# First edge stage of a two-layer graph network: 13 product blocks, and the sum of a tile by node as two matmuls of 64 weight columns by 320 instead of four of 32 by 160

**Profiler page.** How to read it: one execution, slowest core, us unless ns; L and a number is a source line. 1 busy time by engine, 2 the same in 40 slices (tenths; PEclk the granted TensorE clock), 3 DMA queues, 4 the chain that set the end, 5 groups by cost and what they waited for, 6 DMA issues and landing times. The chain is left out here.

```text
span 7656.7 us, 104276 instructions
## 1 busy us (share of the span) xinstructions
PE 4959.2 (65%) x26714; PEld 3107.6 (41%) x26714; DVE 3471.2 (45%) x10031; ACT 982.4 (13%) x2167; POOL 4954.5 (65%) x3605
## 2 busy tenths in 40 slices
PE   5577777777777777777555555454555554348888
PEld 3233333333333333355445444454444544312222
DVE  5344544445444455554222222232223222258998
ACT  1000000000000000043111111111111111110000
POOL 0455555555555555502888888888888888739998
PEclk9878888888788887866666777766666667669999
DMA  3233333333333333345878877877877787678886
GB/s 146 73 81 83 81 81 83 80 82 81 81 83 82 82 82 82 82 144 159 158 157 157 158 156 156 158 154 156 157 158 155 156 158 154 131 268 271 286 282 229
DMA packets 797069, 1065.32 MB, mean 139 GB/s; under 512 B 238536, under 2 KB 602010, under 8 KB 794636
## 3 DMA queue, kind: packets, MB, share of 16 engines
q1 hardware_dynamic: 428868, 745.71, 32.6%
q0 software_dynamic: 313808, 281.85, 23.9%
q10 hardware_dynamic: 54338, 37.12, 1.6%
HBM read 819.33 MB, written 244.92 MB: 139 GB/s over the span
## 5 line engine op out<-in xcount | busy, mean ns | idle before, releaser
L1115 POOL DMA_INDIRECT r_table<-e_sum,e_rows x1616 | 2554.1, 1581 | 549.8 <-issue 367.2
L522 POOL DMA_INDIRECT e_g<-h_table,e_src x1616 | 1608.1, 995 | 1427.0 <-DVE e_pr L95 963.8
L1157 PE MATMUL e_pM<-e_yw,e_oh 128*128 128x160 f32 x3232 | 877.3, 442 | 1480.8 <-DVE e_oh L1186 1440.6
L95 DVE TENSOR_TENSOR e_pr<-e_pW,e_g 128x128 f32<-128x128 f32 (+1 forms) x4848 | 1052.3, 293 | 1503.9 <-remote 1342.7
L613 PE MATMUL e_pS<-e_pr,e_st 128*32 128x160 f32 x12928 | 1040.1, 339 | 729.0 <-issue 726.4
L1157 PEld LDWEIGHTS e_pM<-e_yw,e_oh 128*128 128x128 f32 x3232 | 745.4, 293 | 1591.0 <-DVE e_oh L1186 1432.7
L613 PEld LDWEIGHTS e_pS<-e_pr,e_st 128*32 128x32 f32 x12928 | 527.3, 118 | 1361.5 <-issue 1330.3
L1199 DVE TENSOR_TENSOR e_cand<-e_sum,e_limit 128x32 f32<-128x32 f32 x404 | 78.2, 193 | 1994.8 <-ACT e_sum L1144 1959.8
L601 PE MATMUL e_pW<-e_fc,e_hid 128*128 128x448 f32 x1616 | 815.7, 634 | 7.1 <-issue 7.1
L1167 PE MATMUL e_pE<-e_ms,e_same 128*128 128x168 f32 x3232 | 804.2, 415 | 4.7 <-ACT e_ms L1135 4.7
L1167 PEld LDWEIGHTS e_pE<-e_ms,e_same 128*128 128x128 f32 x3232 | 762.1, 284 | 5.0 <-ACT e_ms L1135 5.0
(11 more groups left out here) (167 smaller groups left out, 4089.9 us busy)
## 6 DMA issues: line engine op xcount, KB each, us to landing
e_rel<-rel_row SPq DMA_DIRECT2D x202, 512.0 KB
e_srow<-in_src_row SPq DMA_DIRECT2D x202, 512.0 KB
e_attr<-in_attr_row SPq DMA_DIRECT2D x202, 500.0 KB
u_rep<-x_table SPq DMA_DIRECT2D x112, 672.0 KB
u_rep<-a_table SPq DMA_DIRECT2D x112, 672.0 KB
e_es<-in_es SPq DMA_DIRECT2D x202, 256.0 KB
u_rep<-x_table SPq DMA_DIRECT2D x112, 448.0 KB
t_table<-e_w ACTq DMA_DIRECT2D x404, 80.0 KB
```

The lines of the kernel that those rows point to most:

```text
L95: mult = lambda o, a, b: nc.vector.tensor_tensor(o, a, b, ALU.mult)
L522: nc.gpsimd.indirect_dma_start(G[:, 2 * k + g, t, :], None, scratch["H0"], bass.IndirectOffsetOnAxis(ap=src[:, k, tile:tile + 1], axis=0)) ...
L1115: nc.gpsimd.indirect_dma_start(scratch["R"][m % 5 if m < 15 else 5], bass.IndirectOffsetOnAxis(ap=rows[:, 2 * k + g, t:t + 1], axis=0), SU ...
L1157: last = nc.tensor.matmul(pM[g][:, t // 2, D * (t % 2):D * (t % 2) + D], OH[:, g, P * t:P * t + P], YW[:, k, g, :], start=True, stop=True)
```

**Starting point.**

| what | us |
|---|---|
| median of 3 executions without a profile | 6698.22 (6687.18 to 6709.45) |
| span of the profiled execution | 7656.7 |
| PE busy in it | 4959.2 (65%) |
| POOL busy in it | 4954.5 (65%) |
| DVE busy in it | 3471.2 (45%) |
| ACT busy in it | 982.4 (13%) |

**Computes.**

```python
h = maximum(layernorm(x), 0)
h_s, h_v = s @ lin1_ws * a / 8, einsum(v, lin1_wv) * a / sqrt(32)
w = silu(edge_scalars @ fc_w1 / 8) @ fc_w2 / 8            # 224 per edge
w1, w2, w3, w4, w5 = split(w, [64, 128, 160, 192])
es, ev = h_s[src], h_v[src]
e0, e1 = edge_attr[:, :1], edge_attr[:, 1:4]
m_s1 = w1 * es * e0
m_s2 = w4 * einsum('eci,ei->ec', ev, e1) / sqrt(3)
m_v1 = (w2 * es)[:, :, None] * e1[:, None, :]
m_v2 = w3[:, :, None] * ev * e0[:, :, None]
m_v3 = w5[:, :, None] * cross(ev, e1) / sqrt(2)
agg = segment_sum([m_s1, m_s2, m_v1, m_v2, m_v3], dst) / 4
# then agg @ lin2, the gates, the residual, and a second layer
```

**Patch.** The products of a tile have 13 blocks in another order, so that two components of the edge attribute can share ten neighbouring (or evenly spaced) blocks. The sum of a tile is two matmuls: weights of 64 columns (the one-hots of two components side by side) by 320 moving columns, each into 64 partitions of a PSUM tile of 320 columns. Half of what they write is used. The carry matmul, the copy by ScalarE and the store to T have 320 columns instead of 160 (T has rows of 1280 values, was 640; the clear and the read leave out the ends and take 1056 values of each, was 640). The products of two tiles take one VectorE instruction over both and one for each tile, in place of six. The host orders the components of the edge attribute (1, 2, 3, 0) for this stage. `general_edges` is a branch that these inputs don't take.

```diff
--- before.py
+++ after.py
@@ -27,26 +27,27 @@
 EIT = HALVES // 2
 GROUPS = 2 * HALVES
 EPAD = HALVES * HT * P
-ATTR = 5 * V
-TROW = 4 * ATTR
-
-
-
-PRODUCTS = 14 * V
-TAKEN = ((9, 1), (2, 1), (0, 2), (0, 1))
-W5, W4, W2 = (0, 3, 6), (5, 8, 1), (2, 4)
-
-
-def taken(row, c):
-
-    start, step = TAKEN[c]
-    return blocks(row, V * start, V * step, 5, V)
+SPAN = 10 * V
+TROW = 4 * SPAN
+UNUSED = 2 * V
+USED = 3 * SPAN + 5 * V - UNUSED
+
+
+
+PRODUCTS = 13 * V
+ORDER = (1, 2, 3, 0)
+W3, W1, W4, W2, W5 = 0, 3, 5, 8, 10
+
+
+def taken(row, pair):
+
+    return row[:, 3 * V:13 * V] if pair == 0 else blocks(row, 0, 7 * V, 2, 5 * V)
 
 
 def column(c, block):
 
-    start, step = TAKEN[c]
-    return ATTR * c + V * ((block - start) // step)
+    r = ORDER.index(c)
+    return SPAN * r + V * (block - (3, 3, 2, 0)[r]) - UNUSED
 YROW = 5 * D
 EPS = 1e-5
 
@@ -85,20 +86,23 @@
                    ap=[lanes, [step * unit, count], [unit, size]])
 
 
+def spread(ap, first, *dims):
+
+    lanes, (unit, _) = ap.ap[0], ap.ap[-1]
+    return bass.AP(tensor=ap.tensor, offset=ap.offset + first * unit, ap=[lanes] + [[step * unit, count] for step, count in dims])
+
+
 def edge_products(nc, out, w, g):
 
     n = out.shape[1]
-    comps = lambda ap: ap.rearrange("p n (i c) -> p n i c", c=V)
-    rows = out[:, :, 0:9 * V].rearrange("p n (i z c) -> p n i z c", i=3, z=3)
-    v = comps(g[:, :, S:D])
-    weight = lambda k, count: w[:, :, 2 * S + V * k:2 * S + V * k + V].unsqueeze(2).to_broadcast([P, n, count, V])
     mult = lambda o, a, b: nc.vector.tensor_tensor(o, a, b, ALU.mult)
-    mult(out[:, :, 9 * V:11 * V], w[:, :, 0:S], g[:, :, 0:S])
-    mult(out[:, :, 2 * V:6 * V].rearrange("p n (h z c) -> p n h z c", h=2, z=2)[:, :, :, 0, :], comps(w[:, :, S:2 * S]), comps(g[:, :, 0:S]))
-    mult(comps(out[:, :, 11 * V:14 * V]), weight(0, 3), v)
-    mult(rows[:, :, :, 0, :], weight(2, 3), v)
-    mult(rows[:, :, 1:3, 2, :], weight(1, 2), v[:, :, 0:2, :])
-    return mult(rows[:, :, 0, 1, :], w[:, :, 2 * S + V:2 * S + 2 * V], v[:, :, 2, :])
+    tile = lambda ap: ap.ap[1][0] // ap.ap[-1][0]
+    mult(spread(out, V * W1, (tile(out), n), (5 * V, 2), (1, S)), spread(w, 0, (tile(w), n), (S, 2), (1, S)),
+         spread(g, 0, (tile(g), n), (0, 2), (1, S)))
+    for t in range(n):
+        last = mult(spread(out[:, t, :], 0, (5 * V, 3), (V, 3), (1, V)), spread(w[:, t, :], 2 * S, (V, 3), (0, 3), (1, V)),
+                    spread(g[:, t, :], S, (0, 3), (V, 3), (1, V)))
+    return last
 
 
 def phase_sems(nc, ctx, prefix=""):
@@ -174,7 +178,7 @@
         ident = sb("n1_ident", [P, P])
         ws = sb("n1_ws", [S, 96 + S])
         wv = sb("n1_wv", [96, 192])
-        zero = sb("n1_zero", [P, 4 * TROW])
+        zero = sb("n1_zero", [P, 4 * USED])
         pT = [ctx.enter_context(nc.psum_tensor(f"n1_pT{k}", [P, 2, P], FP32)) for k in range(2)]
         pO = [ctx.enter_context(nc.psum_tensor(f"n1_pO{k}", [P, 352], FP32)) for k in range(2)]
         x0_in, x_in, a_in, w_in = sem("n1_x0_in"), sem("n1_x_in"), sem("n1_a_in"), sem("n1_w_in")
@@ -220,11 +224,11 @@
             for b in range(0, ROWS // P - 4 + 1, 4):
 
                 pool.wait_ge(h_ready, b // 8 + 1)
-                pool.dma_start(table[:, b:b + 4, :], zero[:, 0:4 * TROW].rearrange("p (b d) -> p b d", b=4)).then_inc(cleared, 16)
+                pool.dma_start(table[:, b:b + 4, UNUSED:UNUSED + USED], zero[:, 0:4 * USED].rearrange("p (b d) -> p b d", b=4)).then_inc(cleared, 16)
                 n += 1
             rest = ROWS // P % 4
-            pool.dma_start(table[:, ROWS // P - rest:ROWS // P, :],
-                           zero[:, 0:rest * TROW].rearrange("p (b d) -> p b d", b=rest)).then_inc(cleared, 16)
+            pool.dma_start(table[:, ROWS // P - rest:ROWS // P, UNUSED:UNUSED + USED],
+                           zero[:, 0:rest * USED].rearrange("p (b d) -> p b d", b=rest)).then_inc(cleared, 16)
             pool.dma_start(scratch["H0"][NPAD:ROWS, :], zero[:, 0:D]).then_inc(cleared, 16)
             pool.dma_start(scratch["Y"][NPAD:ROWS, :], zero[:, 0:YROW]).then_inc(cleared, 16)
             pool.wait_ge(cleared, 16 * (n + 3))
@@ -433,13 +437,13 @@
         EQ = sb("e1_eq", [P, RING, GT, WIN])
         ST = sb("e1_st", [P, RING, GT, 4, WIN])
         PR = sb("e1_pr", [P, HT, PRODUCTS])
-        W = sb("e1_w", [P, 2, ATTR])
+        W = sb("e1_w", [P, 2, SPAN])
         nodes = sb("e1_nodes", [P, WIN])
         fc1 = sb("e1_fc1", [P, P])
         fc2 = sb("e1_fc2", [P, 448])
         pH = pb("e1_pH", [P, GT * P])
         pW = [pb(f"e1_pW{k}", [P, 448]) for k in range(GT)]
-        pS = [pb(f"e1_pS{k}", [P, ATTR]) for k in range(2)]
+        pS = [pb(f"e1_pS{k}", [P, SPAN]) for k in range(2)]
         w_in, w_zeroed, w_scaled, nodes_set = sem("e1_w_in"), sem("e1_w_zeroed"), sem("e1_w_scaled"), sem("e1_nodes_set")
         src_in = [sem(f"e1_src_in{k}") for k in range(2)]
         rel_in = [sem(f"e1_rel_in{k}") for k in range(2)]
@@ -480,7 +484,7 @@
                 wait_from(sp, st_ready, 2 * h - 2)
                 sp.dma_start(rel[:, k, :], scratch["rel_col"][:, bass.ds(HT * h, HT)]).then_inc(rel_in[k], 16)
                 sp.dma_start(attr[:, k, :, :].rearrange("p t c -> p (t c)"),
-                             io["attr_col"][bass.ds(h, 1), :, :].rearrange("h p t -> (h p) t")).then_inc(attr_in[k], 16)
+                             io["attr_win"][bass.ds(h, 1), :, :].rearrange("h p t -> (h p) t")).then_inc(attr_in[k], 16)
                 sp.dma_start(delta[:, k, :], scratch["delta"][:, bass.ds(2 * h, 2)]).then_inc(delta_in[k], 16)
 
             def run():
@@ -609,9 +613,10 @@
                     if t % 2 == 0:
                         pe.wait_ge(pr_ready, GT * q + t + 2)
                     pr = PR[:, GT * g + t, :]
-                    for c in range(4):
-                        last = nc.tensor.matmul(pS[g][WIN * c:WIN * c + WIN, :], ST[:, 2 * k + g, t, c, :],
-                                                taken(pr, c),
+                    for pair in range(2):
+                        last = nc.tensor.matmul(pS[g][2 * WIN * pair:2 * WIN * pair + 2 * WIN, :],
+                                                ST[:, 2 * k + g, t, 2 * pair:2 * pair + 2, :].rearrange("p c j -> p (c j)"),
+                                                taken(pr, pair),
                                                 start=(t == 0), stop=False, skip_group_check=True)
 
                 pe.wait_ge(cy_ready, q + 1)
@@ -700,7 +705,7 @@
         eps = sb("n2_eps", [P, 1])
         a = sb("n2_a", [P, TILES])
         ident = sb("n2_ident", [P, P])
-        TT = sb("n2_t", [P, NSUB, TROW])
+        TT = sb("n2_t", [P, NSUB, USED])
         AG = sb("n2_ag", [P, 2, 480])
         AT = sb("n2_at", [P, 2, 4, P])
         l2s = sb("n2_l2s", [96, 96])
@@ -747,7 +752,7 @@
                     if not (isinstance(i, int) and i == 0):
                         sp.wait_ge(combined, (i - 1) * NSUB + u + 1)
                         sp.wait_ge(copied, (i - 1) * NSUB + u + 1)
-                    sp.dma_start(TT[:, u, :], t_rows[:, bass.ds(i * NSUB + u, 1), :].rearrange("p o d -> p (o d)")).then_inc(t_in[u], 16)
+                    sp.dma_start(TT[:, u, :], t_rows[:, bass.ds(i * NSUB + u, 1), UNUSED:UNUSED + USED].rearrange("p o d -> p (o d)")).then_inc(t_in[u], 16)
 
             tables(0, range(2))
             sp.dma_start(a[:, :], io["node_attr"].rearrange("(p t) o -> p (t o)", t=TILES)).then_inc(a_in, 16)
@@ -807,11 +812,12 @@
                 t_loaded(act, i, u)
 
                 wait_from(act, turned, before(i, u))
-                nc.scalar.activation(AG[:, k, 0:S], TT[:, u, 0:S], ACT.Copy)
+                row = TT[:, u, :]
+                nc.scalar.activation(AG[:, k, 0:S], row[:, column(0, W1):column(0, W1) + S], ACT.Copy)
                 for x in range(3):
-                    first, step = column(1 + x, W2[0]), column(1 + x, W2[1]) - column(1 + x, W2[0])
-                    nc.scalar.activation(blocks(AG[:, k, :], 96 + P * x, V, 2, V), blocks(TT[:, u, :], first, step, 2, V), ACT.Copy)
-                nc.scalar.activation(blocks(AG[:, k, :], 160, 128, 3, V), blocks(TT[:, u, :], S, V, 3, V),
+                    first = column(1 + x, W2)
+                    nc.scalar.activation(AG[:, k, 96 + P * x:96 + P * x + S], row[:, first:first + S], ACT.Copy)
+                nc.scalar.activation(blocks(AG[:, k, :], 160, 128, 3, V), blocks(row, column(0, W3), V, 3, V),
                                      ACT.Copy).then_inc(copied, 1)
 
             def transposed(i, u):
@@ -927,13 +933,13 @@
                 row = TT[:, u, :]
 
                 part = lambda c, block: row[:, column(c, block):column(c, block) + V]
-                nc.vector.tensor_tensor(AG[:, k, S:96], part(1, W4[0]), part(2, W4[1]), ALU.add).then_inc(dot_ready, 1)
+                nc.vector.tensor_tensor(AG[:, k, S:96], part(1, W4), part(2, W4 + 1), ALU.add).then_inc(dot_ready, 1)
                 for x in range(3):
```

(15 more changed lines are left out.)

**Forecast.** The prediction took GpSimd's gathers to pace the first edge stage, with TensorE rising level to 5.0 us a group. 6698 us plus 40 for two equal engines and 5 for T gave 6743, predicted as 6740 us, range 6640 to 6890.

**Outcome.** The kernel needs nearly the same time, 0.43% more.

| | us |
|---|---|
| before, median of 16 executions | 6696.48 (6655.38 to 6709.45) |
| after, median of 16 executions | 6721.3 (6699.52 to 6759.07) |
| ratio | 1.0043, 95% interval 1.0026 to 1.0061 |
| span of the profiled execution of after | 6735.8 |

The change costs about 25 us, 17 to 41 us by the interval. Single executions of either kernel spread over more than that (54 us before, 60 us after), so one profile can't show it. The page of after shows a first edge stage with PE at 9 tenths and at full clock. It ends in the 14th of 40 slices of 168 us.

The account below looks back on a forecast made before the run.

Parts of the forecast that it names:

- the long gaps ahead of the sums: First edge stage: 506.9 us of PE idle before the sums in the profile of before, taken for an effect of profiling.
- 5.14 us a group: First edge stage without profiling: 404 x 7.51 - 958.5 = 2076 us, or 5.14 us for each group of four tiles.
- The strongest rival: First edge stage: starved instruction supply, partly there unprofiled; fewer instructions save 0.4 us a group, 6536 us; faster overall 0.23.
- 16 passes of 320 columns: Sums of a group on TensorE: 8 x 0.29 = 2.3 us when overlapped two at a time, 1.1 us more than before.
- all of TensorE's work: TensorE's group in the edge stage: from 3.63 us to 5.0 us, with 1.1 us for sums and 0.28 us for carry.
- GpSimd still sets the pace: First edge stage: four gathers of 0.95 us, each 0.30 us behind the last, take 5.0 us a group; TensorE has slack.
- The tail in which two halves of 64 columns don't overlap: Sums on TensorE: 16 x 0.29 = 4.6 us a group, total near 7500 us; no chance of its own, slower overall 0.53.
- the price of 0.1 us a group: First edge stage: charge for GpSimd and TensorE at the same pace with in-order waits, 404 x 0.1 = 40 us.
- The clearing and reading of T: T's rows: 1056 instead of 640 values cleared and read, mostly hidden behind other work, charged 5 us.

**Why the prediction was right in its time and wrong in its cause.**

The forecast was 6743 us by its sum and 6740 us as predicted; 6721.3 us was measured, +25 us against a forecast of about +45. That a loss of this size came is in part luck: the sum charged it to TensorE, and what was measured came from elsewhere.

**The main cause** of the measured loss is that the first edge stage takes longer: its last store was issued at 2330.5 us in the profile of the whole kernel after, and at 2291.1 us in that of the kernel before with all behind this stage cut away. Of these 39 us, 27.5 are gathers of GpSimd that take longer, most of them because they start while VectorE makes the one-hots, and 12 are a backlog of stores to T at the end of the stage. These two shares are read from traces. In the whole kernel no run took the loss away: with the stores halved the end was 11 us shorter, but the gathers were 16.5 us longer, and the time was 6717 us.

**The gaps in the profile of before.** The prediction took the long gaps ahead of the sums for an effect of profiling, and read 5.14 us a group. That held. With all behind the first edge stage cut away, the kernel before showed 5.09 us a group in a profile without those gaps, and its profiled span of 2297.0 us was its time without a profile (2299.18 us). The strongest rival, instruction supply that is starved without the profiler too, falls with it. The whole kernel agrees: the 2291.1 us of that cut up to its last store and the 4381.0 us behind this store in the profile of the whole kernel add up to 6672 us, 24 us under the measured median and inside the spread of its executions (6655 to 6709 us). Why one profile of the same instructions has the gaps and another has none stays open.

**The work on TensorE.** The prediction put 16 passes of 320 columns, two at a time, at 2.3 us for each group, and all of TensorE's work at 5.0 us. The trace of after shows the sums at 2.31 us from start to start. GpSimd still sets the pace, as the prediction had it: its gathers follow each other with the same idle time as before, 492 us in all. The tail in which two halves of 64 columns don't overlap, 4.6 us a group for the sums, didn't come. The Trainium skill says in "TensorEngine Tiling (Array Packing)", Key Properties, that different tiles can execute loads and matmuls in parallel; the trace agrees for tiles of 64 columns, since a pass of 448 columns takes 0.40 us, so that 16 of 320 one after the other would take about 4.6 us, and they took 2.31 us.

**The step that failed** is the price of 0.1 us a group, 40 us in all, for two engines at the same pace, and the silence on ScalarE's stores. With TensorE brought to the same load in the kernel before, by matmuls that nothing reads, the cut kernel took 2307 us in place of 2299: 8 us, and its trace has 7 of them as longer gathers. What the change cost came from two other places, both in the first edge stage.

**First, the stores to T, which the prediction didn't price.** They go one after the other, and the copy of a later sum waits for them. Twice the bytes made the step from copy to copy 1.08 us longer: 3.77 to 4.85 us at the end of the stage, where no gather runs. Under load the copies of after came every 5.15 us, and all their idle time was put down to a store. So a chain with some 1.3 us of slack in a group of 5.09 us had none, and fell behind. With only the stores doubled in the kernel before, cut behind this stage, it took 68 us more, and in its trace the gathers waited 56 us more for products. With the stores of after halved the cut took 40 us less (2316 in place of 2356 us): the end of the stage fell from 29 to 13.5 us, and 14 us of idle time between gathers went. In the whole kernel after that idle time was 492.3 us, as in the cut of before (492.4), so there the stores show in the end alone. On such waits the Trainium skill says in "DMA: Bandwidth & Descriptors", Anatomy of one DMA, that a transfer has a fixed cost of about 2 us, most of it the confirmation of the write, for transfers that GpSimd issues. No run here isolates that part. The growth is measured: 1.07 us from issue to the next copy for 80 KB more.

**Second, gathers that start while VectorE makes the one-hots.** GpSimd's gather then waits for the rest of that 0.69 us instruction. The instruction didn't change; how early in it gathers start did. In the cuts the mean gather is 967 ns before and 984 ns after, and 17 ns x 1616 gathers are 27 us. Gathers that start inside this instruction took 26 us on top before and 54 after (47.5 in the whole kernel after). Which part of the change moved them isn't shown: TensorE's load, fewer and wider VectorE instructions and the copy of 320 columns all changed the timing, and only the first was tried alone. Cutting the one-hots into four instructions in the cut of after with halved stores took off 30 us more (2316 to 2286 us), and the sum of the gathers' lengths fell by 34 us. It was tried neither in the kernel before, where this instruction costs gathers 26 us too, nor in the whole kernel. The Trainium skill says in "SBUF — State Buffer", SBUF: two separate sides, that a VectorE instruction with two SBUF inputs, against a GpSimd instruction that reads SBUF, and that GpSimd instruction shut each other out of a shared pair of ports: whichever starts first has it for its whole length. The trace agrees on the gathers, which read their indices from SBUF: a gather is longer by what is left of the instruction less 0.13 us, one that started first isn't, and one that starts inside a product, which has one input in PSUM, isn't either. It doesn't show the other half, that VectorE waits for a gather: one-hots that start while a gather runs take 0.69 us too.

**The size.** In the whole kernel's trace the gathers of after took 2082.3 us and the end of the stage 23.3 us, 27 and 12 us more than in the cut of before: 39 us, inside the interval of 17 to 41 us but above the measured 25. The two causes don't add up in a fixed way. The whole kernel with half-size stores took 6717 us, almost as much as after: its end of stage was 12.6 us, but its gathers had moved to 994 ns. Why they moved there and not in the cut stays open. And the second node stage took 291 us at a mean granted clock of 0.58 in the kernel after cut behind it, and 319 us at 0.50 all through in the whole kernel after, so a whole execution varies by as much as the change costs. The clearing and reading of T, 5 us in the prediction, didn't show: the first gather starts at 225.0 us before and 224.9 us after, and the node stage took 290 and 291 us in the cut kernels.

In the kernels cut behind the first edge stage the loss is larger, 57 us. Stores of 160 KB in place of 80 KB cost 40 of them there, and gathers that take 19 us longer are about all of the other 17. The whole kernel doesn't repeat this split.

**What to carry to other kernels.**

When a layout writes more than it needs, price every serial chain that the extra bytes pass through, here copy and store, against the stage's pace, and not only the engine that the change is about. An engine that sets the pace can be slowed by another that looks idle enough: look at the spread of its instruction times, not only at its waits. A gain or loss found in a part of a kernel need not come back in the whole: the halved stores were worth 40 us in the cut and nothing that could be measured in the whole kernel. And time a stage alone, cut out of the kernel, before a profile is believed that runs 14% longer than the kernel does.

**What the runs showed of the hardware.**

- A GpSimd gather of 0.95 us that starts inside a VectorE instruction of 0.69 us with two SBUF inputs takes up to 0.5 us more. Four instructions of 0.29 us in its place, 0.46 us more VectorE work a group, made the stage 30 us faster. Gathers that start inside a VectorE instruction with one input in PSUM (the products) took no longer.
- Sixteen passes of 128x64 weights by 320 columns took 2.31 us, about twice the 1.23 us of 32 passes of 128x32 by 160, so weights of 64 columns overlap two at a time as those of 32 do four at a time.
- A store of 160 KB in rows of 1280 bytes took 1.07 us longer to release its waiter than one of 80 KB in rows of 640 bytes, though the DMA engines had little else to do: they were busy 12% of the time behind the last gather.
- The same instructions ran at 7.51 us a group in one profile and at 5.09 us in another. In the first, PE stood idle up to 1.1 us between matmuls of a sum with nothing to wait for. Such gaps were absent when the kernel was cut behind this stage, also with four more passes a group. What makes them isn't shown.
- TensorE's granted clock was 0.92 in the edge stage of before cut alone (600 to 2000 us), where it was busy 81% of the time and waited for input once in two groups, and 1.00, the full 2.4 GHz, in that of after, where it was busy 97% of the time. The stage with the higher clock was the slower one. In the second node stage the clock was 0.50 for all of its 319 us in one execution of after, though TensorE was busy 82% of them.
